# Whole turns as 32-bit integers, and the sine's range reduction from PSUM

### What does this kernel compute?

```python
def _quantum_transform(hidden, theta, w_real, w_imag):
    imag = w_imag * jnp.sin(theta + hidden * 0.1)
    quantum_phase = jnp.cos(theta) * w_real + jnp.sin(theta) * w_imag
    return hidden + quantum_phase * imag * 0.1
hidden = jnp.einsum('bsd,df->bsf', x, W1) + b1        # D_MODEL 128, D_FF 512
q = _quantum_transform(hidden, quantum_phases, quantum_weights_real, quantum_weights_imag)
act = jax.nn.relu(q)
return jnp.einsum('bsf,fd->bsd', act, W2) + b2
```

### What was edited?

ScalarE writes the turns of the whole argument straight from PSUM into a 32-bit integer tile. VectorE takes the scaled product in PSUM less that integer. The phase, left out of that difference, is added as a bias of the sine, one value per feature, and the sine's scale is a little smaller. The separate rounding is gone from both engines. VectorE's difference waits for ScalarE's second read of the bank, and TensorE refills the bank after the difference.

```diff
--- before.py
+++ after.py
@@ -19,6 +19,7 @@
 ROUND = 12582912.0
 PI_BELOW = 3.1415925
 TWO_PI_BELOW = 6.283185
+TWO_PI_SAFE = 6.283183
 EPS = 1e-5
 
 
@@ -119,7 +120,7 @@
         w1_raw = scr[:, 6144:6656]
         w2_raw = scr[:, 6656:7168]
         gated = [scr[:, 512 * i:512 * i + 512] for i in range(RING)]
-        whole = [scr[:, 2560 + 512 * i:3072 + 512 * i] for i in range(2)]
+        whole = [scr[:, 2560 + 512 * i:3072 + 512 * i].bitcast(I32) for i in range(2)]
         o_sb = scr[:, 6144:6656]
         y_sb = scr[:, 6656:7168]
         y_t = [scr[:, 4096 + 512 * i:4608 + 512 * i] for i in range(2)]
@@ -159,7 +160,7 @@
         te = sb("te", [P, 3 * 2 * N])
         tp = sb("tp", [P, 4 * 2 * N])
         tr = sb("tr", [P, 4 * 2 * N])
-        cff, tbias = sb("cff", [P, FB]), sb("tbias", [P, FB])
+        cff, tbias, sbias = sb("cff", [P, FB]), sb("tbias", [P, FB]), sb("sbias", [P, FB])
         stat = [sb(f"stat{i}", [P, TG, 6]) for i in range(3)]
         mv = [sb(f"mv{i}", [P, TG, 2]) for i in range(3)]
 
@@ -196,7 +197,7 @@
             "oev ot z2 stats2 var2 rstd2 xn2 x2t x2h x2l "
 
 
-            "fin turn whole fev frac sine mix ah ahp al fout "
+            "fin whole fev frac sine mix ah ahp al fout "
 
             "yev yt z3 stats3 var3 rstd3 res resd")
         S = {n: sem("s_" + n) for n in names.split()}
@@ -247,8 +248,6 @@
 
         TB = 11
         TE = 14
-        ROUND_DVE = (8, 9, 10, 12, 13, 14, 15)
-
 
         turn_read = {"y_turn": S["z1"], "xt_turn": S["xtl"], "o_turn": S["z2"], "x2_turn": S["x2l"],
                      "out_turn": S["z3"]}
@@ -531,26 +530,24 @@
 
                 f = m % FB
                 act.wait_ge(S["fin"], m + 1)
+                if m >= 2:
+                    act.wait_ge(S["frac"], m - 1)
+                av(whole[m % 2], f_ps(m), ACT.Identity, bias=tbias[:, f:f + 1], scale=0.1 * INV_TWO_PI) \
+                    .then_inc(S["whole"], 1)
+
+            def f_hid(m):
+
+                f = m % FB
+                act.wait_ge(S["fin"], m + 1)
                 if m >= FB:
                     act.wait_ge(S["al"], m - FB + 1)
-                av(turn[f], f_ps(m), ACT.Identity, bias=tbias[:, f:f + 1], scale=0.1 * INV_TWO_PI) \
-                    .then_inc(S["turn"], 1)
-                if m in ROUND_DVE:
-                    return
-                act.wait_ge(S["turn"], m + 1)
-                if m >= 2:
-                    act.wait_ge(S["frac"], m - 1)
-                av(whole[m % 2], turn[f], ACT.Copy, bias=ROUND).then_inc(S["whole"], 1)
-
-            def f_hid(m):
-
+                av(hid[f], f_ps(m), ACT.Identity, bias=fc[:, 3 * FB + f:3 * FB + f + 1]).then_inc(S["fev"], 1)
+
+            def f_sine(m):
+
+                act.wait_ge(S["frac"], m + 1)
                 f = m % FB
-                av(hid[f], f_ps(m), ACT.Identity, bias=fc[:, 3 * FB + f:3 * FB + f + 1]).then_inc(S["fev"], 1)
-
-            def f_sine(m):
-
-                act.wait_ge(S["frac"], m + 1)
-                av(turn[m % FB], turn[m % FB], ACT.Sin, scale=-TWO_PI_BELOW).then_inc(S["sine"], 1)
+                av(turn[f], turn[f], ACT.Sin, bias=sbias[:, f:f + 1], scale=TWO_PI_SAFE).then_inc(S["sine"], 1)
 
             def f_high(m):
 
@@ -679,6 +676,7 @@
             stt(cff[:, :], tq[:, 0:FB], 0.1, fc[:, 2 * FB:3 * FB], ALU.mult, ALU.mult)
             link(ts(tbias[:, :], rest[:, N:NA], INV_TWO_PI, None, ALU.mult))
             link(stt(tbias[:, :], fc[:, 3 * FB:4 * FB], 0.1 * INV_TWO_PI, tbias[:, :], ALU.mult, ALU.add))
+            ts(sbias[:, :], tbias[:, :], TWO_PI_SAFE, None, ALU.mult)
 
 
             dve.wait_ge(S["ids"], 16)
@@ -764,12 +762,11 @@
 
             def f_frac(m):
 
-                if m not in ROUND_DVE:
-                    dve.wait_ge(S["whole"], sum(k not in ROUND_DVE for k in range(m + 1)))
-                else:
-                    dve.wait_ge(S["turn"], m + 1)
-                    link(ts(whole[m % 2], turn[m % FB], ROUND, None, ALU.add))
-                stt(turn[m % FB], whole[m % 2], ROUND, turn[m % FB], ALU.subtract, ALU.subtract) \
+                dve.wait_ge(S["whole"], m + 1)
+                dve.wait_ge(S["fev"], m + 1)
+                if m >= FB:
+                    dve.wait_ge(S["mix"], m - FB + 1)
+                stt(turn[m % FB], f_ps(m), 0.1 * INV_TWO_PI, whole[m % 2], ALU.mult, ALU.subtract) \
                     .then_inc(S["frac"], 1)
 
             def f_mix(m):
@@ -941,7 +938,7 @@
                 if m >= FB * G - 2:
                     pe.wait_ge(S["gated"], NB * G)
                 elif m >= 2:
-                    pe.wait_ge(S["fev"], m - 1)
+                    pe.wait_ge(S["frac"], m - 1)
                 w = slice(f * P, (f + 1) * P)
                 three(f_ps(m), w1_h[:, w], w1_l[:, w], x2_h[:, :], x2_l[:, :], True, True,
                       (S["x2l"], m // FB + 1) if f == 0 else None) \
```

More of the change, by code:

```diff
@@ L533, in f_turn @@
                 act.wait_ge(S["fin"], m + 1)
+                if m >= 2:
[5 more added lines that the diff above has]
+                act.wait_ge(S["fin"], m + 1)
                 if m >= FB:
                     act.wait_ge(S["al"], m - FB + 1)
-                av(turn[f], f_ps(m), ACT.Identity, bias=tbias[:, f:f + 1], scale=0.1 * INV_TWO_PI) \
-                    .then_inc(S["turn"], 1)
-                if m in ROUND_DVE:
-                    return
-                act.wait_ge(S["turn"], m + 1)
-                if m >= 2:
-                    act.wait_ge(S["frac"], m - 1)
-                av(whole[m % 2], turn[f], ACT.Copy, bias=ROUND).then_inc(S["whole"], 1)
-            def f_hid(m):
-                f = m % FB
                 av(hid[f], f_ps(m), ACT.Identity, bias=fc[:, 3 * FB + f:3 * FB + f + 1]).then_inc(S["fev"], 1)
```

### Where does the old version spend its time?

How to read it: one execution, slowest core, us unless ns; L and a number is a source line. 1 busy time by engine, 2 the same in 40 slices (tenths; PEclk the granted TensorE clock), 3 DMA queues, 4 the chain that set the end, 5 groups by cost and what they waited for, 6 DMA issues and landing times.

```text
span 222.3 us, 2748 instructions
## 1 busy us (share of the span) xinstructions
PE 149.1 (67%) x849; PEld 110.5 (50%) x849; DVE 165.0 (74%) x339; ACT 113.5 (51%) x198; POOL 141.2 (64%) x137
## 2 busy tenths in 40 slices
PE   0000099600384999998799996999977898475740
PEld 0000025300253888876688885888855666253520
DVE  3999999400623746499756999898999797979971
ACT  6260004310003474443669775988646878649641
POOL 5799998000206799988597995899784782163322
PEclk9999999975555899999999999999999699959655
DMA  4992393123374899964000000000000010001002
GB/s 126 433 413 87 86 234 71 45 102 93 104 173 159 221 202 235 210 204 149 8 0 1 0 0 3 0 0 0 1 1 3 0 49 0 0 0 47 0 0 94
DMA packets 12293, 19.76 MB, mean 89 GB/s; under 512 B 5480, under 2 KB 5608, under 8 KB 11768
## 3 DMA queue, kind: packets, MB, share of 16 engines
q1 hardware_dynamic: 12280, 19.61, 30.0%
HBM read 17.38 MB, written 2.23 MB: 88 GB/s over the span
## 4 chain that ended last, share of the span: by engine, by line
PE 43%; DVE 21%; DMA 12%; POOL 11%; issue 7%; ACT 4%; SPq 1%; ACTq 0%; POOLq 0%; DVEq 0%
PE bank L873 12%; PE bank L869 11%; PE bank L870 11%; POOL hb_l L448 9%; DMA scr<-y_dram 6%; DMA y_dram<-scr 4%; PE bank L843 4%; PE bank L877 3%; POOL rs L438 2%; PE bank L858 2%; DVE scr L713 2%; DVE gbuf L664 2%; DVE kp L667 2%; DVE stat L694 1%; DVE scr L762 1%
## 5 line engine op out<-in xcount | busy, mean ns | idle before, releaser
L448 POOL TENSOR_TENSOR hb_l<-scr,hb_h 128x512 fp32r<-128x512 f32 x64 | 86.7, 1374 | 26.6 <-ACT hb_h L528 26.0
L528 ACT ACTIVATE hb_h<-scr 128x512 fp32r<-128x512 f32 x64 | 39.8, 628 | 36.8 <-DVE scr L762 36.7
L762 DVE SCALAR_TENSOR_TENSOR scr<-bank,gbuf 128x512 f32<-128x512 f32 x64 | 43.2, 684 | 20.2 <-PE bank L873 7.7
L877 PE MATMUL bank<-ident,scr 128*128 128x128 f32 x60 | 11.0, 315 | 25.4 <-DMA scr<-y_dram 15.3
L869 PE MATMUL bank<-xt_h,win_h 128*128 128x512 f32 x64 | 27.5, 430 | 0.6 <-ACT xt_h L521 0.6
L438 POOL TENSOR_TENSOR rs<-ve,nhalf 128x4 f32<-128x4 f32 x11 | 13.2, 1199 | 21.0 <-DVE ve L708 21.0
L873 PE MATMUL bank<-xt_l,win_h 128*128 128x512 f32 x64 | 26.4, 413 | 0.0
L870 PE MATMUL bank<-xt_h,win_l 128*128 128x512 f32 x64 | 26.4, 412 | 0.0
L869 PE MATMUL bank<-hb_h,wout_h 128*128 128x512 f32 x64 | 25.6, 400 | 0.0
L870 PE MATMUL bank<-hb_h,wout_l 128*128 128x512 f32 x64 | 25.4, 397 | 0.0
L873 PE MATMUL bank<-hb_l,wout_h 128*128 128x512 f32 x64 | 25.3, 395 | 0.0
(11 more groups left out here) (147 smaller groups left out, 315.3 us busy)
## 6 DMA issues: line engine op xcount, KB each, us to landing
gbuf<-gates SPq DMA_DIRECT2D x8, 1024.0 KB, 16.4
tbuf<-kpad SPq DMA_DIRECT2D x8, 256.0 KB, 5.6
gbuf<-in_w_in_dram SPq DMA_DIRECT2D x1, 1024.0 KB, 6.4
gbuf<-in_w_out_dram SPq DMA_DIRECT2D x1, 1024.0 KB, 8.4
scr<-in_x_rev_dram SPq DMA_DIRECT2D x1, 1024.0 KB, 10.4
xs<-in_x_dram SPq DMA_DIRECT2D x1, 1024.0 KB, 13.2
y_dram<-scr SPq DMA_DIRECT2D x4, 256.0 KB
out_dram<-scr SPq DMA_DIRECT2D x4, 256.0 KB, 2.5
```

What stands on the lines that cost most here:

```text
L448: tt(hb_l[:, n % RING, :], gated[n % RING], hb_h[:, n % RING, :].bitcast(F32), ALU.subtract) \
L528: av(hb_h[:, n % RING, :], gated[n % RING], ACT.Copy).then_inc(S["hi"], 1)
L762: stt(gated[n % RING], h_ps[n % HR], 0.0, gate_g[g % NGB][:, e * GT:(e + 1) * GT], ALU.max, ALU.mult).then_inc(S["gated"], 1)
L877: last = nc.tensor.transpose(dst[:, c * P:(c + 1) * P], src[:, c * P:(c + 1) * P], ident[:, :])
```

### How fast was the old version?

| what | value |
|---|---|
| time, median of 3 runs (range) | 224.47 us (222.58 to 224.83) |
| span of the profiled execution, its own time | 222.3 us |
| busy: TensorE, VectorE, ScalarE, GpSimd | 149.1, 165.0, 113.5, 141.2 us |
| chain that ended last: TensorE, VectorE, GpSimd | 43%, 21%, 11% |
| busy from 140 to 160 us: TensorE, VectorE, ScalarE, GpSimd | 20.00, 18.14, 17.81, 17.04 us |
| ScalarE's rounding, L543, 9 of them | 632 ns each |
| last group's first low half on VectorE (L789) | starts at 207.45 us |

### What happened to the run time?

New time over old: 1.022, so slower.

The changed kernel is slower: the ratio is 1.022, with a 95% interval of 1.014 to 1.030, some 5 us. The medians are 231.28 us after (229.40 to 233.08, 4 runs) and 224.65 us before (222.58 to 225.17, 4 runs). Every ratio here leaves out disturbed runs, as were two of the four after (233.0 us at a mean granted TensorE clock of 0.88, the other two 229.5 us at 0.90), while a median is of all runs. The profiled execution took 229.54 us, its span was 227.8.

What follows compares the result with a forecast made beforehand. The prediction took the kernel to be bound by coupled queues, the chain of waits 43% TensorE and 21% VectorE. It summed 224.5 + 1.5 + 1.0 + 0.8 = 227.8 us, range 223.5 to 231.5.

Steps and rivals of the forecast that it cites:

- A stall of 1.5 us with each block: Feed-forward blocks: VectorE stands still some 1.5 us per block, its subtraction waiting for ScalarE's read; worked out around 181 us.
- 1.5 us through the first eight blocks, the rest swallowed by the rings: First eight feed-forward blocks: rings of three and five buffers swallow most of the stalls, leaving 1.5 us of loss.
- 1.0 us for blocks 8 to 11: Blocks 8 to 11: stalls from the new order add 1.0 us to the kernel.
- 0.8 us in the last group: Last group: block 13's subtraction moves behind ScalarE's read, to 203.5; first low half 0.8 us later, all on the end.
- TensorE's refill waits for the subtraction: PSUM bank refill: TensorE now waits for VectorE's subtraction, standing still 0.7 us in the block worked out.
- Nothing for the work saved: Up to 7 us of VectorE busy time saved was credited nothing in the sum, as it fills part of the stalls.
- The rival, that the rings swallow every stall and VectorE's saved time shows as 221.5 us: Buffer rings absorb all stalls; nearly half of VectorE's 7 us comes off its waits: 221.5 us; faster by over 1%: 0.15.

### Why was the prediction right in direction, and where its sizes were off?

The main cause of the 2.2%: VectorE's subtraction stands behind ScalarE's later read of the same PSUM bank, and the gating of the next expert block behind the subtraction. VectorE stood idle ahead of its 16 subtractions for 25.7 us, as against 2.1 before. With that wait alone put into the kernel before, and nothing else changed, it took 234.04 us (ratio 1.049), and the changed kernel with the read one slot earlier took 222.91 us (0.991, interval 0.980 to 1.002), so the order makes the loss and not the operations.

- **Forecast of 227.8 us, 3.3 us over the kernel before.** Direction and mechanism were right. The measured ratio of 1.022 is about 5 us, so the forecast had two thirds of it; the median of the changed kernel was 231.28 us, just inside the range of up to 231.5. That the sum came so near is in part luck: the losses that it names measured 1.5, 3.8 and 1.4 us, 6.7 in all where it had 3.3, and the clock, which it doesn't name, gave 1.6 us back.
- **A stall of 1.5 us with each block.** Right as a mean, 25.7 / 16 = 1.6 us, and not for the one block that it was worked out on: block 8 stood 2.66 us, block 9 1.92, block 10 2.96 and block 11 not at all.
- **1.5 us through the first eight blocks, the rest swallowed by the rings.** From the start of the feed-forward blocks to the third group's low half the changed kernel went from 0.56 to 2.07 us behind: 1.5 us, all of it by block 2. Over blocks 3 to 6 VectorE stood for another 7.7 us, and the kernel fell behind by 0.04 us: there the stalls were swallowed, as forecast. But it didn't keep that loss. Right behind, TensorE's 14 matmuls took 3.15 us at a granted clock of 1.00, where before they had taken 4.72 us at 0.64, and it was only 0.51 us behind at block 9's product. The clock wasn't in the forecast.
- **1.0 us for blocks 8 to 11.** This is the term that was mis-sized most: 4.34 - 0.51 = 3.8 us. The forecast had one wait of TensorE, 0.7 us longer, worked out as if ScalarE's read stayed where it was. But ScalarE came late itself, as it waits for VectorE's gating, and the gating behind block 7's subtraction had gone from 173.75 to 177.15 us: the read for block 8 went from 181.97 to 183.28 us, and TensorE's refill behind it from 182.69 to 184.79, 2.10 us late. And the next block was in the same loop, subtraction, gating, high half, sine, reads, subtraction, so that a second refill waited 1.48 us and started at 188.59 instead of 184.93, 3.66 us late. TensorE's waits ahead of the feed-forward products' first matmuls went from 0.5 to 3.6 us.
- **0.8 us in the last group.** Mis-sized: 5.75 - 4.34 = 1.4 us. The cycle of sine, read and subtraction was summed to 1.98 us from the three durations; the changed kernel's subtractions started 2.11 us apart (206.03, 208.14, 210.25) and then 2.35 us, as ScalarE's evacuation of the third group's output (0.69 us) got into the last one. The sine took 0.72 us instead of the 0.63 it was counted with.
- **TensorE's refill waits for the subtraction.** Small at most: that wait alone in the kernel before gave a ratio of 1.011 (1.004 to 1.017) and a median of 225.25 us beside 224.58.
- **Nothing for the work saved.** This step failed, though the error was hidden in the others. The kernel before, with both new waits put in (the subtraction behind the read, the refill behind the subtraction) and its old work kept, took 234.57 us; the profiled spans were 232.9 us for it and 227.8 for the changed kernel. Of these 5.1 us some 3 are TensorE's clock, an estimate from two stretches that took 1.55 and 1.58 us longer at the lower level. Where the clock was full in both, from the first group's low half to the matmuls behind block 2, the way was 30.14 us with the old work and 28.36 with the new: 1.8 us saved in three blocks. VectorE's standing ahead of the first two subtractions was 1.1 us less in all (1.34 and 1.35 us, as against 1.75 and 2.01), and the two themselves 0.8 us less (0.69 each, as against 1.24 and 0.98). The likeliest reason for the shorter waits, which no run isolates, is that ScalarE's removed rounding of 0.63 us sat in the queue ahead of the very read that VectorE now waits for. With the stall taken away, by the read one slot earlier, the kernel with the new work came to 0.991, which can't be told from no change.
- **The rival, that the rings swallow every stall and VectorE's saved time shows as 221.5 us**, was wrong as to the stalls, since the wait alone costs 4.9%: they were swallowed in blocks 3 to 6 only. Only with the read moved did a kernel come near it: 222.91 us.

### What carries over to other kernels?

When an operation moves from an SBUF copy to the PSUM bank itself, it joins the queue of that bank's readers: look up when the other engine's last read comes, and put that read ahead before moving anything. Price a new wait on an in-order engine by what stands behind it and by the loop it closes over the engines, not by its own length; busy time saved is no measure of it, as 14.2 us less of VectorE went with 5 us more in all. Nor is all of such a saving work: the wait alone, with no operation taken out, made VectorE busy for 7.8 us less. And where the order can't be undone for a race, put the new wait alone into the old kernel: it shows the cost of the order apart from the operations.

### What did the runs show of the hardware?

- An edit elsewhere moved where TensorE's clock fell to its lower level: the same 14 matmuls, behind a wait of 2.2 to 2.3 us in both kernels, ran at a granted clock of 0.64 before and of 1.00 after, a difference of 1.57 us in a change worth 5. With the wait alone the clock fell behind block 2 instead, with both waits in both places, and with the read ahead before block 0, at a cost of 1.5 to 1.6 us in each place. What made it fall in one place and not in another wasn't tried.
- The subtraction on a PSUM and a 32-bit integer SBUF operand took 673 to 693 ns for 128x512; on two SBUF operands it had a median of 694 ns and a longest of 1675 ns. So the operands didn't make it faster: only the stretched cases went away, which made the mean 691 instead of 909 ns. It wasn't for coming late: with the read ahead, where VectorE hardly waits, the subtraction stayed at 676 to 692 ns, while the two-SBUF-operand instruction behind the sine (L776) had a mean of 910. The Trainium skill, "SBUF — State Buffer", section "SBUF: two separate sides", has such stretching from a port pair that GpSimd and VectorE operations with two SBUF inputs hold in turn; the steady time of the PSUM form agrees with it, as GpSimd was busy 139.2 us in that run too.
- Not every stretch went by that: the low half of the activation (L786) still has two SBUF operands, and its mean fell from 837 to 683 ns in the changed kernel but was 872 ns with the read ahead. It was 683 ns too with the wait alone put into the kernel before, so there it is VectorE's coming late and not the operands. The four normalising instructions behind block 2 (128x128 each) went the same way, from 3.43 us before to 1.11 us in the changed kernel. That VectorE, coming late, misses GpSimd's instructions is a reading of these numbers and wasn't tried.
- The sine with a bias from a tile took 718 ns at the median, 626 ns without. The Trainium skill, "ScalarE: Activation LUTs", section "What ACT_TABLE_LOAD costs", adds about 93 ns for such an operand; the trace agrees, with 92 ns.
